# Four attentions of a decoder stack: mask matmuls that open their score banks, an earlier query copy, an earlier divide, and row sums taken by the exponentials

## The edit

In attentions 1 and 2 the mask matmuls of banks 0 to 2 now open the banks (start) one turn ahead, each behind the transposes of the bank that they follow, and the score products close them; only bank 3 keeps the old order. The first two projections of k+2 move ahead of the outputs of k. A new semaphore tells when the score products have read the query and the keys; ACT copies the query ahead of all four exponentials, where it was ahead of the last. In attention 3 DVE divides ahead of the scaling of the heads. In attention 0 each exponential also writes its row sum; DVE inverts the 16 sums after the fifth of the six predicated copies, GpSimd widens them to 128 columns, and PE turns that tile over with one transpose in place of the 16 matmuls with ones; DVE then copies the result from PSUM, where it inverted p_den. (widen_sums and invert_sums are called in all attentions but return at once where l is not 0.)

```diff
--- before.py
+++ after.py
@@ -31,6 +31,7 @@
 SCALE8 = float(HD) ** -0.5
 KEY_SCALE = [SCALE8, SCALE8, float(D) ** -0.5, float(HD) ** 0.5]
 MASKED = (1, 2)
+SUMMED = (0,)
 HIDDEN = -3.0e38
 EPS = 1e-5
 GROUP = 4
@@ -117,7 +118,9 @@
         v4 = sb("v4", [S, QUADS, 160])
         xpb = sb("xpb", [S, D])
         nmax = sb("nmax", [S, H])
-        mx = sb("mx", [S, H])
+        esum = sb("esum", [S, H])
+        rsum = sb("rsum", [S, H])
+        rwide = sb("rwide", [S, D])
         rden = sb("rden", [D, S])
         oT = sb("oT", [D, S])
         carrier = sb("carrier", [128, 2])
@@ -225,6 +228,8 @@
         pt_mm = [sem(f"pt_mm{r}") for r in range(QUADS)]
         pt_copied = [sem(f"pt_copied{r}") for r in range(QUADS)]
         o_mm = sem("o_mm")
+        rsum_ready = sem("rsum_ready")
+        rwide_ready = sem("rwide_ready")
         pv_mm = sem("pv_mm")
         rden_ready = sem("rden_ready")
         o_ready = sem("o_ready")
@@ -232,6 +237,7 @@
         xpb_ready = sem("xpb_ready")
         x_added = sem("x_added")
         hideb_ready = sem("hideb_ready")
+        qk_used = sem("qk_used")
 
         tab_mm = sem("tab_mm")
         sig_done = sem("sig_done")
@@ -287,6 +293,10 @@
 
             return l > 0 or not isinstance(k, int) or k >= back
 
+        def summed_before(l):
+
+            return B * sum(1 for i in SUMMED if i < l)
+
         def wq(l, i):
             return wat[:, (4 * l + i) * 128:(4 * l + i + 1) * 128]
 
@@ -411,6 +421,17 @@
                     pool.tensor_tensor(dst, src, by.rearrange("p (r j c) -> p r j c", r=QUADS, j=QH), op)\
                         .then_inc(v4_ready, 1)
 
+                def widen_sums(k):
+
+                    if l not in SUMMED:
+                        return
+                    pool.wait_ge(rsum_ready, summed_before(l) + k + 1)
+                    if follows(l, k):
+                        pool.wait_ge(pv_mm, n0 + k)
+                    pool.tensor_tensor(rwide[:].rearrange("p (h d) -> p h d", d=HD),
+                                       rsum[:].unsqueeze(2).broadcast_to([128, H, HD]),
+                                       ones[:].rearrange("p (h d) -> p h d", d=HD), ALU.mult).then_inc(rwide_ready, 1)
+
                 def bias_x(k):
 
                     if follows(l, k):
@@ -451,22 +472,27 @@
                     def body(k, p):
                         bias_x(k)
                         spread_v(k + 1, 1 - p)
+                        widen_sums(k)
 
                     body(0, 0)
                     with pool.Fori(0, (B - 2) // 2) as pair:
                         body(2 * pair + 1, 1)
                         body(2 * pair + 2, 0)
                     bias_x(B - 1)
+                    widen_sums(B - 1)
                 elif l in MASKED:
                     hide_row(0)
                     spread_v(0)
                     hide_row(1)
                     bias_x(0)
                     with pool.Fori(0, B - 2) as k:
+                        widen_sums(k)
                         spread_v(k + 1)
                         hide_row(k + 2)
                         bias_x(k + 1)
+                    widen_sums(B - 2)
                     spread_v(B - 1)
+                    widen_sums(B - 1)
                     bias_x(B - 1)
                 else:
                     roots(0)
@@ -650,30 +679,42 @@
 
                 def denominators(k):
 
-                    for j in range(QH):
-                        for r in range(QUADS):
-                            q = slice(32 * r, 32 * r + 32)
-                            m = nc.tensor.matmul(p_den[q, :], ones4[:, 32 * j:32 * j + 32], probT[:, r, j * S:(j + 1) * S],
-                                                 start=(j == 0), stop=(j == QH - 1))
-                    m.then_inc(pv_mm, 1)
+                    if l not in SUMMED:
+                        for j in range(QH):
+                            for r in range(QUADS):
+                                q = slice(32 * r, 32 * r + 32)
+                                m = nc.tensor.matmul(p_den[q, :], ones4[:, 32 * j:32 * j + 32],
+                                                     probT[:, r, j * S:(j + 1) * S],
+                                                     start=(j == 0), stop=(j == QH - 1))
+                        m.then_inc(pv_mm, 1)
+                        return
+                    pe.wait_ge(rwide_ready, summed_before(l) + k + 1)
+                    nc.tensor.matmul(p_den, rwide[:], ident,
+                                     start=True, stop=True).then_inc(pv_mm, 1)
 
                 def project(k):
                     pe.wait_ge(o_ready, n0 + k + 1)
                     nc.tensor.matmul(p_y, oT[:], wq(l, 3), start=True, stop=True).then_inc(y_mm, 1)
 
+                def hide_keys(k, r, opens):
+
+                    if opens:
+                        pe.wait_ge(exp_done[r], n0 + k)
+                    pe.wait_ge(hideb_ready, n0 - B + k + 1)
+                    return nc.tensor.matmul(pbank[r], hider[:], hideb[:].unsqueeze(1).broadcast_to([128, QH, S]),
+                                            start=opens, stop=not opens)
+
                 def hidden_scores(k):
 
                     pe.wait_ge(q_ready, n0 + k + 1)
                     pe.wait_ge(k4_ready, n0 + k + 1)
+                    pe.wait_ge(exp_done[QUADS - 1], n0 + k)
                     for r in range(QUADS):
-                        pe.wait_ge(exp_done[r], n0 + k)
-                    for r in range(QUADS):
+                        last = r == QUADS - 1
                         q = slice(32 * r, 32 * r + 32)
-                        nc.tensor.matmul(pbank[r], qT[q, :], k4[q, :, :].rearrange("p j s -> p (j s)"), start=True, stop=False)
-                    pe.wait_ge(hideb_ready, n0 - B + k + 1)
-                    for r in range(QUADS):
-                        nc.tensor.matmul(pbank[r], hider[:], hideb[:].unsqueeze(1).broadcast_to([128, QH, S]),
-                                         start=False, stop=True).then_inc(s_mm[r], 1)
+                        nc.tensor.matmul(pbank[r], qT[q, :], k4[q, :, :].rearrange("p j s -> p (j s)"),
+                                         start=last, stop=not last).then_inc(qk_used if last else s_mm[r], 1)
+                    hide_keys(k, QUADS - 1, False).then_inc(s_mm[QUADS - 1], 1)
 
                 def turn_tokens7(k):
 
@@ -703,27 +744,26 @@
 
                     pe.wait_ge(k4_ready, n0 + 1)
                     turn_tokens7(1)
+                    for r in range(QUADS - 1):
+                        hide_keys(0, r, True)
 
                     def body(k, left=5, first=False):
 
                         if left > 1:
                             hidden_scores(k + 1)
+                        if left > 2:
+                            project_qv(k + 2)
                         if not first:
 
                             pe.wait_ge(k4_ready, n0 + min(k + 2, B) if isinstance(k, int) else n0 + k + 2)
-                            pe.wait_ge(xT_copied, n0 + min(k + 3, B) if isinstance(k, int) else n0 + k + 3)
                             outputs(k)
                             denominators(k)
-                        if left > 1:
-                            turn(k + 1, 0)
-                        if left > 2:
-                            project_qv(k + 2)
-                        if left > 1:
-                            turn(k + 1, 1)
-                        if first:
-
-                            pe.wait_ge(xT_copied, n0 + 2)
-                        else:
+                        for r in range(2):
+                            if left > 1:
+                                turn(k + 1, r)
+                            if left > 2:
+                                hide_keys(k + 2, r, True)
+                        if not first:
                             project7(k)
                         if left > 2:
                             project_k7(k + 2)
@@ -731,6 +771,9 @@
                             turn_tokens7(k + 3)
                         if left > 1:
                             turn(k + 1, 2)
+                        if left > 2:
+                            hide_keys(k + 2, 2, True)
+                        if left > 1:
                             turn(k + 1, 3)
 
                     body(-1, first=True)
@@ -1017,7 +1060,7 @@
                 def leave_query(k):
 
                     act.wait_ge(qv_mm, n0 - B + k + 1)
-                    act.wait_ge(s_mm[QUADS - 1], n0 + k)
+                    act.wait_ge(qk_used, n0 - B + k)
                     nc.scalar.activation(qT, p_q, ACT.Identity, bias=cols[:, 2 * l:2 * l + 1]).then_inc(q_ready, 1)
 
                 def leave_heads(k, p=0):
@@ -1068,10 +1111,16 @@
 
                     if follows(l, k):
                         act.wait_ge(pt_mm[r], n0 + k)
+                        if l in SUMMED:
+                            act.wait_ge(rsum_ready, summed_before(l) + k)
                     for j in range(QH):
                         h = QH * r + j
```

(46 more changed lines are left out.)

## The program it belongs to

```python
# attention 0: learned contextual positions
logits = einsum('bhqd,bhkd->bhqk', Q, K) / sqrt(d)
scores = softmax(logits + cope(Q, logits, pos_emb), axis=-1)
# cope: gates = sigmoid(logits); pos = reversed cumsum of gates, capped at 63;
#       interpolates Q @ pos_emb between floor(pos) and ceil(pos)
out = einsum('bhqk,bhkd->bhqd', scores, V) ... @ Wo_w.T + Wo_b

# attentions 1 and 2: the same without positions, with a mask
scores = where(mask, q k / sqrt(d) , -1e9)       # 2: padding & triangular mask
att = softmax(scores, axis=-1)

# attention 3: no mask, but a layer norm over each head of q and k
q = layernorm(x_query @ Wq) * sqrt(8);  k = layernorm(k)
attn = softmax(einsum('bhqd,bhkd->bhqk', q, k), axis=-1)
x = x + attention(layernorm(x), context)
```

## Where the time went without the edit

| | |
|---|---|
| median of 3 runs | 3032.38 us (3031.14 to 3034.41) |
| profiled execution | 3034.4 us, span 3032.3 us |
| busy over the span | PE 84%, DVE 70%, ACT 53%, POOL 12% |
| attention 0, 300 to 900 us | PE 493.08, DVE 582.24, ACT 380.46, POOL 32.28 us busy of 600; granted PE clock 0.89 |
| attention 2, 2000 to 2100 us | PE 96.19, DVE 84.71, ACT 74.69, POOL 14.88 us busy of 100; clock 1.00 |
| attention 3, 2300 to 2400 us | PE 77.55, DVE 86.26, ACT 70.89, POOL 55.90 us busy of 100; clock 1.00 |
| reciprocal of p_den, 128x128 (L1465) | 122.2 us in 128, mean 955 ns |
| exponential of one head (L1074) | 570.7 us in 2048, mean 413 ns |

### Its profile

How to read it: one execution, slowest core, us unless ns; L and a number is a source line. 1 busy time by engine, 2 the same in 40 slices (tenths; PEclk the granted TensorE clock), 3 DMA queues, 4 the chain that set the end, 5 groups by cost and what they waited for, 6 DMA issues and landing times. The chain is left out here.

```text
span 3032.3 us, 67869 instructions
## 1 busy us (share of the span) xinstructions
PE 2532.5 (84%) x22988; PEld 1946.9 (64%) x22988; DVE 2112.1 (70%) x3999; ACT 1605.4 (53%) x4063; POOL 351.5 (12%) x812
## 2 busy tenths in 40 slices
PE   2788878787878748997999997999857777799998
PEld 1555656565556545665999995666425556699997
DVE  4999999999999867887111115888778887533333
ACT  2566666666666416775344433777117775344443
POOL 0000000000000001112000000111015554000000
PEclk9898989898888869997999998999779998899999
DMA  2000000000000000000000000000000000000001
GB/s 86 2 3 2 3 2 3 2 3 2 3 2 2 1 0 9 9 9 17 8 14 7 14 0 5 9 8 8 0 6 14 16 14 14 4 10 10 10 10 31
DMA packets 41609, 28.04 MB, mean 9 GB/s; under 512 B 8528, under 2 KB 37712, under 8 KB 41424
## 3 DMA queue, kind: packets, MB, share of 16 engines
q1 hardware_dynamic: 41552, 27.29, 3.1%
HBM read 25.18 MB, written 2.10 MB: 9 GB/s over the span
## 5 line engine op out<-in xcount | busy, mean ns | idle before, releaser
L1074 ACT ACTIVATE attention_space<-pb,nmax 128x128 f32<-128x128 f32 x2048 | 570.7, 413 | 187.5 <-DVE nmax L1408 127.0
L1742 DVE SCALAR_TENSOR_TENSOR X<-pb,expert_space,X 128x128 f32<-128x128 f32 x768 | 216.2, 344 | 586.3 <-PE pb L940 585.7
L1249 ACT ACTIVATE expert_space<-pb,expert_space 128x512 f32<-128x512 f32 x512 | 323.8, 687 | 469.9 <-PE pb L929 443.1
L634 PE MATMUL pb<-cst,attention_space 128*128 128x128 f32 x2048 | 372.6, 312 | 170.8 <-ACT attention_space L1074 166.6
L940 PEld LDWEIGHTS pb<-expert_space 128*128 128x128 f32 x4096 | 484.6, 192 | 32.9 <-DVE X L1742 18.6
L940 PE MATMUL pb<-expert_space 128*128 128x128 f32 x4096 | 486.2, 276 | 18.9 <-ACT expert_space L1249 18.9
L1353 DVE COPY_PREDICATED attention_space<-attention_space 128x1552 f32<-128x1552 uint8 (+2 forms) x192 | 447.8, 2332 | 7.5 <-DVE attention_space L1344 1.7
L634 PEld LDWEIGHTS pb<-cst,attention_space 128*128 128x128 f32 x2048 | 251.1, 156 | 258.9 <-ACT attention_space L1074 234.3
L929 PE MATMUL pb<-XTs,w1s 128*128 128x512 f32 x1536 | 396.7, 403 | 1.0 <-POOL w1s L488 1.0
L929 PEld LDWEIGHTS pb<-XTs,w1s 128*128 128x128 f32 x1536 | 278.4, 190 | 52.8 <-issue 1.9
L1408 DVE TENSOR_REDUCE nmax<-pb 128x4 f32<-128x512 f32 x384 | 238.5, 684 | 73.1 <-PE pb L675 68.1
(11 more groups left out here) (223 smaller groups left out, 3764.9 us busy)
## 6 DMA issues: line engine op xcount, KB each, us to landing
ctxb<-ctx_t SPq DMA_DIRECT2D x128, 64.0 KB, 1.7
expert_space<-f_w SPq DMA_DIRECT2D x16, 256.0 KB, 2.8
expert_space<-f_w SPq DMA_DIRECT2D x32, 128.0 KB, 2.1
ctxv<-ctx_t SPq DMA_DIRECT2D x32, 64.0 KB, 1.7
out<-X SPq DMA_DIRECT2D x1, 2048.0 KB, 8.7
wat<-attn_w SPq DMA_DIRECT2D x1, 1024.0 KB
attention_space<-iota_in SPq DMA_DIRECT2D x1, 516.0 KB
wf<-f_w SPq DMA_DIRECT2D x1, 512.0 KB
```

The lines of the kernel that those rows point to most:

```text
L634: t = nc.tensor.transpose(pbank[4 + r % 2][:, j * S:(j + 1) * S], prob[:, QH * r + j, :], ident)
L1074: e = nc.scalar.activation(prob[:, h, :], src, ACT.Exp, bias=nmax[:, h:h + 1])
L1249: nc.scalar.activation(hT[g % 2][:, c, :], pbank[(g * nch + c) % H_BANKS][:, :], ACT.Gelu, bias=b1b[p][:, c:c + 1]).then_inc(e_gelu, 1)
L1742: a = V.scalar_tensor_tensor(X[:, b, :], pbank[4 + g % Y_BANKS][:, t * D:(t + 1) * D], WGT[:, bass.ds(2 * pair + (b * n + p), 1)], X[:, b, ...
```

## Forecast, written ahead of the run

The prediction took the first attention to be bound on both PE and DVE. Its terms, 62 + 19 - 22 + 16 = +75 us on 3032 us, became 3095 us after allowing for unseen slack, range 3030 to 3150.

## Timing with the edit

Run time went up by 4.2%.

The changed kernel took 3158.45 us (3156.68 to 3160.66, 4 runs) where the kernel before took 3032.9 us: a ratio of 1.0415, 95% interval 1.0396 to 1.0433. It is slower by 126 us (125.55). The forecast was 3095 us, 62 us more than before, so the loss is twice the one forecast, and the time lies above the range.

A forecast was written before the change was run, and what follows sets the result against it.

The forecast's parts named there:

- what bounds the stage: First attention, 32 turns: bound by PE and DVE alike, so delaying PE up to the last base-term matmul delays the turn.
- when the widened sums come: First attention: widening ends near 609.4, tables begin near 609.7 instead of 607.75; about 2.0 us a turn, +62 us.
- the row sums: First attention: storing sums costs each of 16 exponentials 0.03 to 0.1 us; 0.6 us a turn, +19 us, an estimate.
- the masked attentions: Attentions 1 and 2: of 1.0 us DVE idle before each maximum, 0.35 us is gained, x62 = -22 us.
- the last attention: Attention 3: a 1.25 us divide moves the scaling from 2403.65 to about 2404.2; 0.5 us a turn, +16 us.
- slack that no row showed: Whole kernel: an allowance for unseen slack, applied to the +75 us sum before saying 3095 us.
- The sign: Whole kernel: slower, at chance 0.77, against 0.18 for faster and 0.05 for within 0.2%.

The follow-up runs named there:

- the round trip alone: Changed kernel with the first attention's exponentials not taking row sums; a tile of ones is still inverted, widened, transposed and copied: 3181.35 us, ratio 1.0491.

## Review

### Why the prediction had the right sign and too small a size

**The main cause of the 126 us is a wait that the change puts into TensorE's queue in the first attention.** The matmuls with ones that gave the denominators needed nothing but the probabilities. Their replacement, one transpose of the widened row sums, needs DVE to invert and GpSimd to widen them, and everything behind it on PE (the tables and positions of the next sequence, and through them the next maximum) waits too: 71.2 us in 31 turns for the sums themselves. With the sums inverted one predicated copy earlier and widened ahead of the spreading of v, all else of the change kept, the kernel took 3058.7 us instead of 3158.45: 100 us. With only PE's order changed, so that the tables run inside the wait, it took 3074.4 us: 84 us. The whole loss by this part of the change is 138 us (3158.45 against 3020.48 us with the sums undone), of which 100 go with the wait (the lower clock behind it included). The remaining 38 us are, by what else is in the kernel, the taking of the row sums less the matmuls with ones that it saves; no run measured that difference by itself. The other parts of the change gave 11 us back.

**Right: what bounds the stage.** The prediction said that PE and DVE were level in the first attention, so that a delay of the tables delays the turn. The trace of the changed kernel shows it: PE's work from the tables to the last base term keeps its order and its short breaks but begins 3.6 us later and, with the lower clock, takes 1.5 us more; DVE idles 135.6 us in 32 maxima where it idled 11.7 us in 6, and a turn takes 35.27 us instead of 30.75. With DVE idle before the maximum, the 0.5 us that the reciprocal saves on DVE cannot show.

**The step that failed: when the widened sums come.** The prediction took about 1.1 us for the widening, from the spreading of v, which had taken 1.12 us beside a predicated copy, and had the tables start about 2.0 us later, +62 us. That 1.12 us was not the cost of a shared resource but the distance to the end of the copy: it ran from 607.14 to 608.26, and the copy beside it ended at 607.97. From 300 to 900 us of the eight traces, the spreading of v and the widening each ended 0.23 to 0.30 us after the copy that they met, whether they took 1.1 or 2.5 us; only spreadings that began just before a copy's end ended later, up to 0.43 us after it. With DVE idle the widening took 0.40 us. In the changed kernel the outputs, and with them the spreading of v, come later than before, so the spreading meets the sixth copy and the widening has to stand behind it. With plain exponentials the spreading is early, and the widening itself meets the sixth copy and takes 2.53 us. Either way the sums come with the sixth copy's end: the tables began 16.35 us after the maximum where it was 12.71, so 3.6 us later and not 2.0. That the copy holds GpSimd off is read from these ends, and from the run with the earlier sums, which came out as that rule had it (3058.7 us in an expected 3045 to 3090); no run took the copy away.

The Trainium skill, page "SBUF — State Buffer", says in its section "SBUF: two separate sides" that VectorE and GpSimd share a pair of ports under an exclusive lock, which a VectorE operation with two SBUF inputs takes against a GpSimd operation that reads SBUF; the predicated copy reads data and mask from SBUF, and the 2.53 us of the widening agree. The same page, section "A bandwidth-pool intuition that's wrong (but worth ruling out)", gives "DVE-end + ~115 ns" for the end of the block in a case of its own; here the end of the GpSimd operation lies 230 to 300 ns behind the copy.

**Left out: TensorE's granted clock.** After the wait the clock fell to 0.50 (1.2 GHz) for about 3 us. In the turn shown the tables took 0.6 us longer and the positions 4.74 us instead of 3.73; over the stage the positions lost 0.35 us a turn (131.1 against 120.0 us in 32 turns). The outputs ahead of the wait also ran at the lower level, 1.94 us instead of 1.29. The prediction had no term for it. Filling the wait with the 16 old matmuls (32 passes), which adds work, brought 28 us (3130.01 us), and the positions back to 119.9 us. What a kernel with the full clock throughout would take was not measured.

**Mis-sized: the row sums.** The prediction gave them 0.6 us a turn, +19 us, from a guess of 0.03 to 0.1 us each. With the sums taken and never read the kernel took 3081.94 us against 3020.48, so alone they cost 61 us, 1.97 us a turn. Each exponential carries a read of the accumulator and starts 0.35 us after the one before it instead of some 0.25. In one turn of the changed kernel and one of before the fourth bank's transposes began 9.06 us after the maximum instead of 7.56, so 1.5 us later; PE idles longer between the banks' transposes, and the outputs and the matmuls with ones behind them took 3.3 us instead of 2.3 at the lower clock.

**The terms don't add.** The row sums alone cost 61 us, the round trip alone, with plain exponentials, 161 (3181.35 us), both together 138; so the round trip adds 77 us to a kernel that takes the row sums, and 161 to one that does not. The end of the sixth copy sets when PE goes on, with or without the row sums, so their delay hides in the wait. With them PE idles less before it (1.96 against 3.50 us in the turns shown), and from the tables' first pass to the positions it takes 2.4 us instead of 3.2 (means of 16 turns); that the shorter idle time keeps the clock up is the likely reason, not a tested one.

**Right: the masked attentions.** Forecast were -22 us; their stages became 9.4 and 10.4 us shorter, -20 together. The maxima lost a part of their wait (1.0 to 0.43 us a turn), and the reciprocal waits for PE a little longer (0.16 to 0.31 us). The mixture of experts between and behind the attentions took 4 to 5 us more (4.9 in the changed kernel, 4.2 with the sums undone), which no run explains.

**Wrong size: the last attention.** Forecast were +16 us from a scaling that begins 0.55 us later; the stage became 1.7 us longer. In the turn looked at, the scaling began only 0.26 us later against its maxima (3.80 instead of 3.54): the divide starts as soon as the maxima end, 2.60 us after they began, and the denominators were ready by then, at 2.45 us, where the forecast counted from denominators that ended at 2.73 us. That most of the 0.26 us do not show in the turn was read from the trace only, and no run tested it.

So of the forecast +75 us, the wait was +62 where 100 go with it, the sums +19 where 38 remain, the masks -22 and -20, the last attention +16 and +2. The 3095 us are 12 us below this sum (3032 + 75 = 3107), for slack that no row showed; the sum itself would still have been 51 us short. The sign was right for the reason given, a wait on the path to the next maximum. The size was not, and the 14 us too many for the last attention made the miss smaller by luck.

### What to carry to other kernels

Before work is moved from one engine to a chain over three, look at what stands behind the last link in its queue: on an in-order engine everything behind it is late by the wait, and moving the consumer behind the tables' four passes, or the producer ahead by one long copy, recovered 84 and 100 us of 138 here. Read a GpSimd duration beside a long VectorE copy as a distance to that copy's end, not as a cost. Ask also what a new idle stretch on TensorE does to the matmuls after it, and don't add the prices of two delays that end at the same gate.

### What the hardware showed that was not expected

- An exponential that also gives a row sum is followed by an instruction of its own, ACTIVATION_READ_ACCUMULATOR, 253 ns by the record; 128x128 exponentials started 0.35 us apart with it and some 0.25 us apart without.
- The widening, a GpSimd operation of 128x128 that takes 0.40 us with DVE idle, took 2.52 to 2.56 us beside one predicated copy of 128x2032 or 128x2048, and ended 0.23 to 0.25 us after it.
- 32 added passes a turn, put into an idle stretch of TensorE, made the kernel 28 us faster.
